# Order of the initial loads and transposes, and sixteen identity transposes ahead of the first gather, in an attention and expert kernel

## The edit

Each of the initial loads gets a semaphore of its own. They are issued in the sequence WQ, first x tile, WK, the biases of Q and K, WV, bias table, bV, second x tile, WO, router weight, expert biases, bO. TensorE turns WQ, the first x tile, WK, WV and the table before the first products; WO, the router weight and the expert biases are turned at the end of tile 0. VectorE builds the relative-bias rows in the middle of tile 0, between the two halves of its splits, and SyncE stores them and issues the 2 MB load that depends on them (`load_bias_q(0, 0)`) among and after the stores of tile 0. Weights are turned into PSUM banks 4 to 7. After the last transpose of the search TensorE turns the identity sixteen times into bank 3, whose contents nothing reads, before it waits for VectorE's reading of the sorted lists.

```diff
-            for n, w in enumerate((WQ, WK, WV, WO)):
-                sp.dma_start(w_nat[:, n, :, :], w.rearrange("(t p) i -> p t i", p=P)).then_inc(loaded_w, 16)
-            sp.dma_start(wr_nat[:, :], Wr).then_inc(loaded_w, 16)
...
+            def load_w(n, w, sm):
+                sp.dma_start(w_nat[:, n, :, :], w.rearrange("(t p) i -> p t i", p=P)).then_inc(sm, 16)
+
+            def load_x(n, u):
+                sp.dma_start(x_sb[:, u], x.rearrange("b t d -> (b t) d")[bass.ds(n * QB, QB), :].rearrange(
+                    "(a p) d -> p a d", p=P)).then_inc(x_loaded[u], 16)
+
+            load_w(0, WQ, s["loaded_wq"])
+            load_x(0, 0)
+            load_w(1, WK, s["loaded_wk"])
+            with nc.allow_non_contiguous_dma(reason="two small bias vectors, one element to a partition"):
+                for n, b in enumerate((bQ, bK)):
+                    sp.dma_start(bqk[:, 2 * n:2 * n + 2], b.rearrange("(t p) -> p t", p=P)
+                                 ).then_inc(s["loaded_bqk"], 16)
+            load_w(2, WV, s["loaded_wv"])
             sp.dma_start(tab_nat[:, :, :],
-                         table[MAXLEN - 1:2 * MAXLEN - 1, :].rearrange("(r p) h -> p r h", p=P)).then_inc(loaded_w, 16)
+                         table[MAXLEN - 1:2 * MAXLEN - 1, :].rearrange("(r p) h -> p r h", p=P)
+                         ).then_inc(s["loaded_table"], 16)
+            sp.dma_start(bV_b[:, :], bV.rearrange("(a n) -> a n", a=1).to_broadcast([P, D])
+                         ).then_inc(s["loaded_bv"], 16)
+            load_x(1, 1)
+            load_w(3, WO, s["loaded_wo"])
+            sp.dma_start(wr_nat[:, :], Wr).then_inc(s["loaded_wr"], 16)
...
-            load_x(0, 0)
-            load_x(1, 1)
-
-            sp.wait_ge(s["bias_step"], 8)
-            sp.dma_start(bias_dram[:, :, :], wide_h[:, :, :]).then_inc(s["bias_stored"], 16)
-            sp.dma_start(biasw_dram[:, :], wide[:, :]).then_inc(s["bias_stored"], 16)
...
+            sp.dma_start(bO_b[:, :], bO.rearrange("(a n) -> a n", a=1).to_broadcast([P, D])
+                         ).then_inc(s["loaded_bo"], 16)
+
+            def store_bias():
+                sp.wait_ge(s["bias_step"], 8)
+                sp.dma_start(biasw_dram[:, :], wide[:, :]).then_inc(s["bias_stored"], 16)
+                sp.dma_start(bias_dram[:, :, :], wide_h[:, :, :]).then_inc(s["bias_stored"], 16)
...
-
-            sp.wait_ge(s["bias_stored"], 32)
-            load_bias_q(0, 0)
...
@@ -505,10 +511,15 @@
                     load_x(n + 2, n % 2)
                 store_split(n, 0)
                 store_split(n, 1)
+                if n == 0:
+                    store_bias()
                 store_split(n, 2)
                 if n in (4, 6):
                     store_rows(0, (n - 4) // 2)
                 store_split(n, 3)
+                if n == 0:
+                    sp.wait_ge(s["bias_stored"], 32)
+                    load_bias_q(0, 0)
                 store_values(n)
...
+            for n in range(3):
                 dve.wait_ge(turned, n + 1)
-                dst = WT[:, n] if n < 3 else WOT
+                dst = WT[:, n, :, :].rearrange("p t o -> p (t o)")
                 if n == 0:
-                    V.tensor_scalar(dst[:, :, :].rearrange("p t o -> p (t o)"), ps[:, n, :], DK ** -0.5, None, ALU.mult
-                                    ).then_inc(turned_copied, 1)
+                    V.tensor_scalar(dst, ps[:, 4 + n, :], DK ** -0.5, None, ALU.mult).then_inc(turned_copied, 1)
                 else:
-                    V.tensor_copy(dst[:, :, :].rearrange("p t o -> p (t o)"), ps[:, n, :]).then_inc(turned_copied, 1)
-            dve.wait_ge(turned, 5)
-            V.memset(WrT[:, :, E:64], 0.0)
-            for q in range(4):
-                V.memset(quarter0[32 * q:32 * q + 32, :], float(QUARTER * q))
-            V.tensor_copy(WrT[:, :, 0:E], ps[:, 4, 0:DT * E].rearrange("p (t e) -> p t e", e=E)
-                          ).then_inc(turned_copied, 1)
-            dve.wait_ge(turned, 6)
-            V.tensor_copy(b1T[:, :].rearrange("p (n j) -> p j n", j=2),
-                          ps[:, 5, 0:E * S * 2].rearrange("p (j n) -> p j n", j=2)).then_inc(turned_copied, 1)
-            V.tensor_copy(b2T[:, :].rearrange("p (n h) -> p h n", h=2),
-                          ps[:, 5, 4 * 96:4 * 96 + 2 * E].rearrange("p (h n) -> p h n", h=2)).then_inc(turned_copied, 1)
-            dve.wait_ge(turned, 7)
-            V.tensor_copy(tabT[:, :], ps[0:H, 6, :]).then_inc(s["bias_step"], 1)
-
-            V.memset(wide[:, :], 0.0).then_inc(s["bias_step"], 1)
-            dve.wait_ge(s["bias_step"], 2)
-            V.tensor_scalar(wide[:, P:P + MAXLEN], tabT[:, :], tabT[:, MAXLEN - 1:MAXLEN], None, ALU.subtract
-                            ).then_inc(s["bias_step"], 1)
-            dve.wait_ge(s["bias_step"], 3)
-            V.tensor_copy(wide_h[:, 0, :], wide[:, 0:768]).then_inc(s["bias_step"], 1)
-            dve.wait_ge(s["bias_step"], 4)
-            V.tensor_tensor(wide_h[:, 1, :], wide[:, 0:768], wide_h[:, 0, :], ALU.subtract).then_inc(s["bias_step"], 1)
-            dve.wait_ge(s["bias_step"], 5)
-
-            V.memset(wide[:, 0:P], NEG).then_inc(s["bias_step"], 1)
-            V.memset(wide_h[:, 0, 0:P], MASKED).then_inc(s["bias_step"], 1)
-            V.memset(wide_h[:, 1, 0:P], 0.0).then_inc(s["bias_step"], 1)
-
-
-            dve.wait_ge(loaded_w, 16 * 10)
+                    V.tensor_copy(dst, ps[:, 4 + n, :]).then_inc(turned_copied, 1)
+                if n == 0:
+                    dve.wait_ge(s["loaded_bqk"], 32)
+                    V.tensor_scalar(bqk_s[:, 0:2], bqk[:, 0:2], DK ** -0.5, None, ALU.mult
+                                    ).then_inc(s["bqk_scaled"], 1)
+                    V.tensor_copy(bqk_s[:, 2:4], bqk[:, 2:4]).then_inc(s["bqk_scaled"], 1)
+            dve.wait_ge(s["loaded_bv"], 16)
             dve.wait_ge(s["v_cleared"], 2)
-            V.tensor_scalar(bqk_s[:, 0:2], bqk[:, 0:2], DK ** -0.5, None, ALU.mult).then_inc(s["bqk_scaled"], 1)
-            V.tensor_copy(bqk_s[:, 2:4], bqk[:, 2:4]).then_inc(s["bqk_scaled"], 1)
             dve.wait_ge(s["bqk_scaled"], 2)
+
+            def keep_later_weights():
+                dve.wait_ge(turned, 5)
...
+            def bias_wide():
+                dve.wait_ge(turned, 4)
+                V.tensor_copy(tabT[:, :], ps[0:H, 7, :]).then_inc(s["bias_step"], 1)
+
...
                 lead_dve(n, (4, 5))
                 keep_values(n, 0)
+                if n == 0:
+                    bias_wide()
                 lead_dve(n, (6, 7, 8, 9))
                 rest_of(n, 2)
...
                 lead_dve(n, (12, 13))
                 keep_values(n, 1)
+                if n == 0:
+                    keep_later_weights()
                 lead_dve(n, (14, 15))
...
-            pe.wait_ge(loaded_w, 16 * 10)
-            for n in range(4):
...
+            def turn_w(n, bank):
...
-            pe.wait_ge(turned_copied, 7)
-            pe.wait_ge(s["bias_step"], 1)
...
+            def turn_table():
+                pe.wait_ge(s["loaded_table"], 16)
+                for r in range(4):
+                    last = tp(ps[0:H, 7, r * P:(r + 1) * P], tab_nat[:, r, :], ident[:, :])
+                last.then_inc(turned, 1)
+
+            def turn_later_weights():
+                pe.wait_ge(s["loaded_wo"], 16)
+                pe.wait_ge(turned_copied, 3)
+                turn_w(3, 4)
+                pe.wait_ge(s["loaded_wr"], 16)
+                pe.wait_ge(s["bias_step"], 1)
+                for it in range(DT):
+                    last = tp(ps[:, 7, it * E:(it + 1) * E], wr_nat[:, it * P:(it + 1) * P], ident[0:E, 0:E])
+                last.then_inc(turned, 1)
+                pe.wait_ge(s["loaded_b1"], 16)
...
+            pe.wait_ge(s["loaded_wq"], 16)
+            turn_w(0, 4)
             turn_x(0)
+            pe.wait_ge(s["loaded_wk"], 16)
+            turn_w(1, 5)
+            pe.wait_ge(s["loaded_wv"], 16)
+            turn_w(2, 6)
+            turn_table()
+            pe.wait_ge(turned_copied, 3)
             for n in range(8):
+                if n == LEAD_TILE:
+                    pe.wait_ge(turned_copied, 7)
                 queries_keys(n, 0)
...
                 project_values(n, 1)
+                if n == 0:
+                    turn_later_weights()
                 lead_pe(n, (12, 13, 14, 15))
...
             turn_sorted(0, ps[:, 2, :])
+            for n in range(16):
+                tp(ps[:, 3, (n % 4) * P:(n % 4 + 1) * P], ident[:, :], ident[:, :])
             pe.wait_ge(s["top_read"], 3)
```

More of the change, by code:

```diff
@@ L204, in moe_layer @@
         names = """dve_passed pool_passed pe_passed
-            loaded_w loaded_b1 loaded_b2 zeroed consts bqk_scaled v_cleared turned turned_copied bias_step bias_stored
+            loaded_wq loaded_wk loaded_wv loaded_wo loaded_wr loaded_table loaded_bqk loaded_bv loaded_bo
```

(68 more changed lines are left out.)

## The program it belongs to

```python
# x: (2, 2048, 256); 16 heads of 16; 48 experts, 128 tokens each
q, k, v = (heads(x @ W.T + b) for W, b in ((WQ, bQ), (WK, bK), (WV, bV)))
scores = q @ k.T / sqrt(16) + rel_pos_table[clip(i - j + 511, 0, 1022)]   # causal
x = layernorm(x + softmax(scores) @ v @ WO.T + bO)
vals, idx = top_k((x @ Wr.T).T, 128)          # each expert takes its tokens
xg = x[idx]
y = (gelu(xg @ W1 + b1) @ W2 + b2) * softmax(vals)
out = layernorm(x + scatter_add(idx, y))
```

## The kernel as it stood

| | |
|---|---|
| median of 3 runs | 1555.26 us (1554.69 to 1557.81) |
| profiled execution | 1560.67 us, its span 1558.3 us |
| TensorE busy | 1363.0 us, 87% of the span |
| VectorE busy | 1106.8 us, 71% |
| ScalarE busy | 743.0 us, 48% |
| mean granted TensorE clock | 0.953 |

### Profiler output for the unedited kernel

The page is one execution under the profiler, slowest core; times in us unless marked ns, Lnnn a source line. Parts: engine busy times, 40 slices in busy tenths (PEclk is TensorE's granted clock), DMA queues, the critical chain, the costliest instruction groups (busy, mean ns, idle before and its releaser), DMA issues.

```text
span 1558.3 us, 31279 instructions
## 1 busy us (share of the span) xinstructions
PE 1363.0 (87%) x12240; PEld 663.4 (43%) x12240; DVE 1106.8 (71%) x3414; ACT 743.0 (48%) x1207; POOL 243.9 (16%) x296
## 2 busy tenths in 40 slices
PE   6898999999999999999999999999770099999980
PEld 4554333333333323333333333322660099999970
DVE  4478777777777777787778877860479878863336
ACT  2433555555555556466456456457330034444434
POOL 3322100000000000000000000000320134445434
PEclk9999999999999999999999999999885599999995
DMA  5876523122143112212212200000569268988858
GB/s 167 249 245 226 160 80 73 38 75 67 57 152 73 56 59 67 66 59 66 66 59 61 72 5 6 9 4 5 179 229 369 76 183 239 251 236 240 249 141 323
DMA packets 157043, 196.35 MB, mean 126 GB/s; under 512 B 29408, under 2 KB 117376, under 8 KB 155808
## 3 DMA queue, kind: packets, MB, share of 16 engines
q1 hardware_dynamic: 147680, 181.76, 37.9%
q0 software_dynamic: 9216, 12.59, 4.0%
HBM read 149.75 MB, written 48.75 MB: 127 GB/s over the span
## 4 chain that ended last, share of the span: by engine, by line
PE 74%; DVE 12%; ACT 6%; DMA 3%; issue 2%; SPq 1%; POOL 1%; ACTq 0%; DVEq 0%; POOLq 0%
PE banks L1471 15%; PE banks L1460 14%; PE banks L1418 14%; PE banks L1675 12%; PE banks L1432 5%; ACT probs L775 5%; PE banks L1690 3%; DVE dump L957 3%; PE banks L1392 2%; PE banks L1579 2%; DVE mpart L961 2%; DVE top_i L1102 1%; DVE top_v L1100 1%; DVE logits L1104 1%; PE banks L1483 1%
## 5 line engine op out<-in xcount | busy, mean ns | idle before, releaser
L775 ACT ACTIVATE probs<-banks 128x1024 f32<-128x1024 f32 (+3 forms) x640 | 538.2, 893 | 413.4 <-PE banks L1432 319.2
L957 DVE CUSTOM_DVE_ANT_0 dump<-banks,bq 128x512 f32<-128x512 f32 (+3 forms) x896 | 520.6, 630 | 144.3 <-PE banks L1460 142.3
L1460 PE MATMUL banks<-K,Q 96*128 96x512 bf16 (+3 forms) x1280 | 435.6, 351 | 17.8 <-DVE mpart L957 5.9
L1418 PE MATMUL banks<-Q,K 99*128 99x512 bf16 (+3 forms) x1280 | 402.2, 349 | 14.6 <-ACT probs L775 11.5
L1471 PE MATMUL banks<-probs,Vs 128*32 128x512 f32 (+3 forms) x2560 | 300.0, 541 | 0.2 <-ACT probs L775 0.2
L1460 PEld LDWEIGHTS banks<-K,Q 96*128 96x128 bf16 x1280 | 123.8, 97 | 320.0 <-DVE mpart L957 149.8
L961 DVE TENSOR_REDUCE mpart<-banks 128x1 f32<-128x512 f32 (+3 forms) x384 | 189.4, 551 | 53.3 <-PE banks L1460 52.8
L1675 PE MATMUL banks<-xgT,w 128*128 128x128 f32 x1536 | 195.9, 287 | 1.2 <-DVE xgT L1263 1.2
L1418 PEld LDWEIGHTS banks<-Q,K 99*128 99x128 bf16 x1280 | 121.4, 98 | 176.4 <-ACT probs L775 106.6
L1675 PEld LDWEIGHTS banks<-xgT,w 128*128 128x128 f32 x1536 | 186.8, 198 | 9.6 <-issue 9.6
L837 ACT ACTIVATE hid<-banks,b_c 128x128 f32<-128x128 f32 x384 | 109.4, 368 | 152.0 <-PE banks L1675 152.0
(11 more groups left out here) (165 smaller groups left out, 1087.2 us busy)
## 6 DMA issues: line engine op xcount, KB each, us to landing
w<-L_ffn_W SPq DMA_DIRECT2D x48, 1024.0 KB, 6.0
bq<-bias_wide SPq DMA_DIRECT2D x8, 2048.0 KB, 8.5
w<-L_ffn_W SPq DMA_DIRECT2D x48, 256.0 KB, 9.4
v_groups<-v_st SPq DMA_DIRECT2D x8, 1024.0 KB, 7.7
Vs<-v_groups SPq DMA_DIRECT2D x8, 1024.0 KB, 4.9
q_split<-parts SPq DMA_DIRECT2D x48, 128.0 KB
k_split<-parts SPq DMA_DIRECT2D x48, 128.0 KB
Q<-q_split SPq DMA_DIRECT2D x32, 192.0 KB, 3.0
```

What stands on the lines that cost most here:

```text
L775: nc.scalar.activation(probs[:, kt % 2, half, :, q0:QB], ps[:, 2 * half:2 * half + 2, q0:QB], ACT.Exp).then_inc(s["exp_done"], 1)
L957: V.tensor_tensor_reduce(out=dump[:, place, 0:width], in0=bank[:, 0:width], in1=bq_of[p][:, h, col:col + width][:, ::-1], scale=1.0, scala ...
L1418: last = mm(ps[:, h, q0:QB], lhsT=Ks[p][0:ROWS + MROWS, h, kt * P:(kt + 1) * P], rhs=Qs[p][0:ROWS + MROWS, h, qb * QB + q0:(qb + 1) * QB], ...
L1460: mm(ring_bank(g, (t, h))[:, 0:(hi - lo) * P], lhsT=Qs[p][0:ROWS, h, i * P:(i + 1) * P], rhs=Ks[p][0:ROWS, h, lo * P:hi * P], start=True, ...
```

## On the chip

The kernel needs nearly the same time, 0.38% less.

| | before | after |
|---|---|---|
| median of 6 runs each | 1556.26 us (1552.44 to 1560.25) | 1550.66 us (1547.31 to 1551.75) |
| profiled execution, its span | 1560.67 us, 1558.3 us | 1551.37 us, 1549.5 us |

The ratio is 0.9962, with a 95% interval of 0.9943 to 0.9980: 5.6 us by the medians, 3.1 to 8.9 us by the interval. The two profiled executions lie 8.8 us apart by their spans, so the steps that are read from the traces add up to more than the medians show.

What follows compares the result with a forecast made beforehand. The prediction took TensorE to be on the path that sets the end at the start and the first expert; gains of 6 us and 1.5 us summed to 7.5 us, giving 1548 us, range 1542 to 1553.5.

Steps and rivals of the forecast that it cites:

- The start: Kernel start: first projection at about 12 us instead of 20.80, 8 to 9 us sooner; likeliest gain kept 6 us.
- the sum: Whole kernel: 6 us gained at the start plus 1.5 us at the first expert, 7.5 us.
- The bias rows: Tile 0: VectorE's 4.45 us of bias rows between its halves delay the second half by about 2 us.
- the prediction's counter-case: Projection stage: bq and bias stores hold back tiles 0 and 1, late transposes add 2 us: 1557 us; slower 0.04.
- The place of bq: Projection stage: the 2 MB load moves from free queue time behind the first stores, so not all the start's gain stays.
- The bound of 3 us: Projection stage: if transfers alone set the pace, only the shift from 24.34 to about 21 us, some 3 us, remains.
- The sixteen identity transposes: First expert: run while TensorE would idle, cost nothing on the path, may bring the clock's rise forward: 1.5 us gained.

## Review

### Why the prediction was right in its total and wrong in four of its terms

The prediction was 1548 us (1542 to 1553.5), faster; the measured median is 1550.66 us against 1556.26 before, ratio 0.9962 (0.9943 to 0.9980). The main cause of the gain is the earlier start of the first tile: TensorE no longer waits for all ten loads and turns only what tile 0 needs, so its first products begin at 9.81 us instead of 20.80, and ScalarE reaches the third quarter of tile 0 13.82 us sooner. About five of these are lost again by tile 2, most of them to the new place of the 2 MB load of bq (the bias by query for the first group), and the rest is carried to the end. The other parts of the change do not give the gain: without the identity transposes the changed kernel's ratio was 0.9955 (0.9937 to 0.9972), and the new place of bq, put alone into the kernel before, made that 0.3% slower.

**The start was forecast at 8 to 9 us and brought 13.82 us.** The mechanism was right and the term too small for two reasons. First, the prediction put 4 us of transposes and copies behind 7 to 8 us of loads. The last of these loads did land then: WV was issued at 3.30 us and landed 3.8 us later, the table at 3.81 us and 3.5 us later. But TensorE had turned WQ from 3.71 us and the first x tile, landed at 5.22 us, from 5.27 us while they were under way. So the first products began at 9.81 us, 11.0 us sooner than before. Second, the first eight products took 3.81 us instead of 6.65. In the kernel before each was some 0.85 us long; in the kernel after they take 0.43 us each from about the second on, after transposes from 3.71 us on with short gaps. This repeats: in six executions with the new start the eight took 3.67 to 3.89 us, in two with the old one 6.58 and 6.65 us. (Transposes of like length, from 11.16 to 17.37 us, had no such effect in the kernel before; why not is open.) That was 2.8 us that the sum did not have. The granted clock column gives no help here, as it reads 1.00 in both traces where the products are still long; their durations tell.

**The bias rows were forecast to delay tile 0's second half by 2 us; they delayed VectorE by 1.7 us, and the lead fell by something else.** ScalarE began tile 0's third quarter 13.82 us sooner, VectorE's step behind it began only 12.12 us sooner (20.40 instead of 32.52), and GpSimd ended the fourth quarter 12.99 us sooner. But the start of tile 1 did not wait for them: ScalarE waited there for TensorE's products. The turns of WO, the router weight and the expert biases, which the sum left out and only the prediction's counter-case named (at 2 us), took TensorE from 21.39 to 22.98 us ahead of tile 1. Those 1.6 us are nearly all of the 1.8 us by which the lead fell, from 13.82 to 12.03 us; the rest is in the first products of tile 1.

**The place of bq mattered as foreseen, and cost 3.3 us of the lead.** The prediction said that the 2 MB, moved from free time into a stretch that the transfers fill, might leave as little as 3 us of the gain and likely 6. From tile 1 to tile 2 the lead fell from 12.03 to 8.77 us. With the new place of bq and of the bias stores put alone into the kernel before, tile 2 began 4.05 us later and the kernel became 0.3% slower, ratio 1.0034 (1.0016 to 1.0051). With the bias rows, their stores and bq put back ahead of tile 0's stores in the changed kernel, tile 2 began 2.66 us sooner and tile 7 2.68 us sooner. The bound of 3 us, though, took the transfers alone to set the pace. In that picture the place of the 2 MB within the busy stretch would not matter, and it did: the lead at tile 7 was 8.5 us with bq behind the stores of tile 0, 5.0 us behind those of tile 1, and 11.2 us ahead of all stores. What the trace shows is a stall in one queue: behind bq, the first Q store of tile 1 took 3.75 us to issue and ScalarE waited 7.52 us for the stores of that quarter of the tile; with a quarter of the load it took 0.58 us and the wait was 4.15 us. The Trainium skill's page "DMA: Bandwidth & Descriptors", section "Queues, rings and completion order", states that each DMA engine takes the descriptors of a ring in order. The trace agrees: whichever tile's stores stood behind bq were held up, those of tile 1 here and those of tile 2 with bq one tile later, when tile 3 began at 62.02 us instead of 58.07. The prediction's counter-case, in which this stall and the late transposes would eat the whole gain and the time end at 1557 us, failed on size: the stall ate 3.3 and the transposes 1.6 of 13.8 us.

**The sixteen identity transposes were forecast at 1.5 us and gave nothing measurable.** They ended 2.31 us ahead of the gathered rows. The trace of the kernel after, and then of the kernel before, from there to the end of the first expert's products:

```profile
1230.66 3.67 PE L1688 MATMUL banks<-ident 128*128 128x128 f32 x16
...
1236.64 0.67 PE L1708 MATMUL banks<-ident,xg 128*128 128x128 f32 x2 [2.31 <-DMA xg<-normed,idx_c]
...
1237.92 5.96 PE L1720 MATMUL banks<-xgT,w 128*128 128x128 f32 x32 [0.61 <-DVE xgT L1287]
```

```profile
1245.84 0.68 PE L1663 MATMUL banks<-ident,xg 128*128 128x128 f32 x2 [5.91 <-DMA xg<-normed,idx_c]
...
1247.12 6.25 PE L1675 MATMUL banks<-xgT,w 128*128 128x128 f32 x32 [0.61 <-DVE xgT L1263]
```

The products took 5.96 us instead of 6.25. In three executions without the sixteen turns they took 5.93, 6.25 and 6.40 us, in four with them 5.88, 5.96, 5.97 and 6.00 us, at most half a microsecond of difference. With 25 turns, which left 0.49 us idle, they took 4.01 us at a granted clock of 1.00, in the one execution that was taken. So the forecast failed in the step that work in TensorE's idle time would bring the clock's rise forward: sixteen turns ended too soon. Whether they were too short or the idle time behind them undid them is open, as the 25 changed both. Without any turns the changed kernel's ratio was 0.9955 (0.9937 to 0.9972), as good as with them, but that interval alone would not exclude 1.5 us; the products' durations do.

**After the projections of the tiles, the lead also moved by what the change does not touch.** In the profiled execution after, the granted clock was 0.57 from 136 to 144 us, where the same work had 1.00 before, and the lead fell from 8.10 to 6.57 us by the eleventh exponential of attention. At the output projection the lead grew from 7.02 us at the first transposes to 9.14 us at the last router logits; 1.1 us of this came in the first sixteen products, which took 4.71 instead of 5.81 us as the clock rose sooner. Neither belongs to the change. With the identity transposes left out, the changed kernel kept its lead at the first group (9.05 and 9.04 us), and at the projection it lost, from 8.08 to 7.06 us, although its first sixteen products were short too, 4.94 us; what took the lead there is open. The Trainium skill's page "TensorE: Matmul & The Clock Gate", section "Part 1: The HAM clock gate (the "warmup" mystery)", says that the moment of the rise is not tied to the kernel's start and varies from run to run. The traces agree: over eight executions those sixteen products took from 4.63 to 5.96 us. How much of the scatter of the times, some 4 us among six runs after, comes from this was not tried.

That the total came out is luck in part. The sum of 7.5 us came near the measured 5.6 us because errors met: a start set 5 us too low, losses up to tile 2 that came to 5.1 us where about 2.5 were set, and transposes counted at 1.5 us that gave none. By the traces the lead was 8.5 us at tile 7 and 8.8 us at the end; that the medians show 5.6 us of it lies within the interval, and no run here splits that difference further.

### What to carry to other kernels

Order the first loads and transposes by their first use, and look at what their new place does to the first products: here these took 2.8 us less. Before a big load moves out of the free time ahead of the first stores, look at what stands behind it in the same queue: 2 MB placed behind tile 0's stores cost 2.7 to 4.3 us at tile 7, and behind tile 1's 3.5 us more. Work that keeps TensorE's clock up has to last until the real work comes; sixteen turns that ended 2.3 us early gave nothing measurable, and nine more of them 2.2 us in one execution.

### What the runs showed of the hardware

A transfer's issue itself can stall: SyncE's issue of one 128 KB store took 0.57 us at the least and 0.58 us in the median, and the longest one took 3.5 to 4.6 us in the five kernels that have the whole 2 MB load among the stores, always in the tile that stood behind it. The load is not the only cause: in the kernel before, with bq issued some 20 us earlier, a store of tile 1 took 2.43 us. And the same work met the clock at different points: the first expert's 32 products, with nothing changed around them, took from 5.93 to 6.40 us.
